# A new order of the work on each engine inside the layer stacks of an eight-core transformer kernel

**Trace summary.** The page is one execution under the profiler, slowest core; times in us unless marked ns, Lnnn a source line. Parts: engine busy times, 40 slices in busy tenths (PEclk is TensorE's granted clock), DMA queues, the critical chain, the costliest instruction groups (busy, mean ns, idle before and its releaser), DMA issues. The chain is left out here.

```text
span 3274.3 us, 95297 instructions; the slowest of 8 cores (3246.8 to 3274.3 us)
## 1 busy us (share of the span) xinstructions
PE 2792.1 (85%) x39408; PEld 1876.9 (57%) x39408; DVE 2122.0 (65%) x3947; ACT 1693.9 (52%) x3013; POOL 1415.4 (43%) x1532
## 2 busy tenths in 40 slices
PE   6986899898989987899878888989898779858985
PEld 2444677666767764243356666766676534435773
DVE  5744776777777762977267777777777377254535
ACT  3354566666666652255556666666666434412221
POOL 1004766676776651000086767676766200022310
PEclk9897988999999996699879999999999889977876
DMA  1003222222222221000032223222322120010000
GB/s 49 2 2 97 61 67 75 66 76 79 75 73 74 61 61 44 1 2 1 32 92 62 73 69 84 77 82 64 90 54 61 42 65 1 5 63 7 2 2 7
DMA packets 88725, 163.48 MB, mean 50 GB/s; under 512 B 21092, under 2 KB 23599, under 8 KB 86888
## 3 DMA queue, kind: packets, MB, share of 16 engines
q1 hardware_dynamic: 88296, 157.40, 16.9%
HBM read 55.84 MB, written 0.52 MB: 17 GB/s over the span
## 5 line engine op out<-in xcount | busy, mean ns | idle before, releaser
L694 POOL TENSOR_TENSOR f_t<-f_t 128x512 f32<-128x512 f32 x384 | 489.6, 1275 | 396.3 <-DVE f_t L560 395.5
L1338 ACT ACTIVATE h_e<-banks 128x1024 f32<-128x1024 f32 (+1 forms) x288 | 281.7, 978 | 319.3 <-PE banks L1240 231.6
L708 POOL TENSOR_TENSOR f_qn<-f_t,f_rn 128x512 f32<-128x512 f32 x384 | 400.6, 1044 | 16.0
L1355 DVE TENSOR_REDUCE h_nm<-banks 128x1 f32<-128x512 f32 (+3 forms) x640 | 359.1, 603 | 69.6 <-PE banks L1278 42.3
L291 PE MATMUL banks<-c_ident,f_qn 128*128 128x128 f32 x1536 | 252.9, 289 | 103.1 <-ACT f_pt L464 92.4
L578 DVE TENSOR_REDUCE f_nm<-banks 128x8 f32<-128x512 f32 x192 | 132.4, 690 | 321.4 <-PE banks L309 321.2
L451 ACT COPY f_vt<-banks 128x512 f32<-128x512 f32 x192 | 112.9, 588 | 414.3 <-PE banks L284 413.8
L557 DVE TENSOR_TENSOR f_t<-banks,f_lt 128x512 f32<-128x512 f32 x384 | 259.9, 677 | 33.6 <-ACT f_sq L434 17.5
L291 PEld LDWEIGHTS banks<-c_ident,f_qn 128*128 128x128 f32 x1536 | 166.0, 143 | 200.9 <-issue 121.7
L1278 PE MATMUL banks<-h_ks,h_qs 128*128 128x512 bf16 (+3 forms) x640 | 244.8, 402 | 29.2 <-DVE h_nm L1355 15.4
L560 DVE TENSOR_TENSOR f_t<-banks,f_lt 128x512 f32<-128x512 f32 x384 | 261.3, 681 | 0.0
(11 more groups left out here) (256 smaller groups left out, 6034.6 us busy)
## 6 DMA issues: line engine op xcount, KB each, us to landing
f_v<-f_vt SPq DMA_DIRECT2D x576, 128.0 KB, 2.4
f_v<-f_vt SPq DMA_DIRECT2D x384, 64.0 KB, 2.0
f_wraw<-in_f_wa SPq DMA_DIRECT2D x60, 256.0 KB, 3.0
f_w<-in_f_w SPq DMA_DIRECT2D x12, 533.0 KB, 4.2
f_wo<-in_f_wo SPq DMA_DIRECT2D x12, 512.0 KB, 7.2
h_stack<-in_h_stack SPq DMA_DIRECT2D x3, 1536.0 KB, 8.5
f_k<-in_f_wa SPq DMA_DIRECT2D x2, 1536.0 KB, 7.8
h_tab<-in_h_tab SPq DMA_DIRECT2D x2, 1024.0 KB, 6.6
```

What stands on the lines that cost most here:

```text
L694: nc.gpsimd.tensor_tensor(T3[:, n % 3, :], T1[:, n % 2, :], T2[:, n % 2, :], ALU.add).then_inc(S["t3_done"], 1)
L708: nc.gpsimd.tensor_tensor(QN[:, m % 2, :].rearrange("p (h d) -> p h d", d=DH), T3[:, m % 3, :].rearrange("p (h d) -> p h d", d=DH), RN[:, ...
L1338: nc.scalar.activation(E[:, n % EBUF, :, :, c0:FT], ps[:, :, :, c0:FT], ACT.Exp, scale=scale).then_inc(S["exp_done"], 1)
L1355: nc.vector.tensor_reduce(out=NM[:, cq % 2, k, qt, h:h + 1], in_=ps[:, 0:w], axis=AX, op=ALU.max, negate=True).then_inc(S["job_done"], 1)
```

**Starting point.**

| quantity | value |
|---|---|
| runs | 3260.3, 3264.12, 3276.07 us |
| profiled execution | 3276.38 us, span 3274.3 us on the slowest core |
| busy over the span | TensorE 85%, VectorE 65%, ScalarE 52%, GpSimd 43% |
| 700 to 1150 us (inside the first stack) | TensorE busy 403.08 us, VectorE 338.47, ScalarE 292.66, GpSimd 307.42; granted TensorE clock 1.00 |
| slots in that stretch (first rotation, L557) | 94 |
| ScalarE, mean of one there | exponential L428 642 ns; squares L434 596 ns; copies of a bank L451 588 ns, L458 587 ns, L464 581 ns; squared rest L477 417 ns |

**Task.**

```python
def attn_layer(x, Wqkv, qs, ksc, Wo):
    q, k, v = split(x @ Wqkv)                       # 3 x 1024 columns, per head below
    q = l2norm(q) * qs; k = l2norm(k) * ksc
    q = q * cos * scale + rotate_half(q) * sin * scale
    k = k * cos * inv + rotate_half(k) * sin * inv
    ...
    attn = softmax(where(mask, -max, q k^T * 8))    # 32 queries by 64 keys per window
    return concat_heads(attn @ v) @ Wo

def ffn_layer(x, g, bln, W1, b1, W2, b2):
    xn = layernorm(x) * g + bln
    a, gate = split(xn @ W1 + b1)                   # 2 x 341 columns
    return a * gelu(gate) @ W2 + b2

for i in range(6):
    x = attn_layer(shift_tokens(x), ...) + x
    x = ffn_layer(shift_tokens(x), ...) + x
```

**Change tried.** The constants move some jobs by a slot. In a slot TensorE now begins with scores (even) or values (odd), then transposed weights (even) or value rows (odd), then the next projection, the output projection and the feed-forward's products, and last the transposed queries or keys. `turn_free` looks for the last use of the bank in the new order. ScalarE does the exponential first, and the three gelus of a chunk lie between its copies in one slot, the third behind the squares. On GpSimd the softmax weights' scaling moves from the head of a slot to the end of the slot before. The engines' operations and their sizes are the same.

```diff
-NORM_AT, TURN_AT, VALUES_AT, SCORES_AT, PT_AT, OUT_AT = 2, 3, 4, 8, 11, 15
-MEAN_AT, GATES_AT, GATED_AT, DOWN_AT = 20, 25, 26, 27
+NORM_AT, TURN_AT, VALUES_AT, SCORES_AT, PT_AT, PV_AT, OUT_AT = 2, 3, 5, 8, 10, 11, 15
+MEAN_AT, GATES_AT, GATED_AT, DOWN_AT = 20, 24, 25, 26
...
 turn_free
+            for slot in range(n, n - 4, -1):
+                if slot < n and 0 <= slot - TURN_AT < BLOCKS:
+                    return eng.wait_ge(S["qkev_done"], slot - TURN_AT + 1)
+                if (slot < n or second) and value_job(slot) is not None:
+                    return eng.wait_ge(S["vev_done"], value_job(slot) + 1)
+                if (slot < n or second) and group_job(slot, PT_AT) is not None:
+                    return eng.wait_ge(S["ptev_done"], group_job(slot, PT_AT) + 1)
...
 TensorE
                 for n in range(SLOTS):
+                    if group_job(n, SCORES_AT) is not None:
+                        scores(group_job(n, SCORES_AT))
+                    if group_job(n, PV_AT) is not None:
+                        values(group_job(n, PV_AT))
                     if value_job(n) is not None:
                         value_rows(n, value_job(n))
                     if group_job(n, PT_AT) is not None:
                         turn_weights(n, group_job(n, PT_AT))
                     if n + 1 < BLOCKS:
                         project(n + 1)
-                    if group_job(n, SCORES_AT) is not None:
-                        scores(group_job(n, SCORES_AT))
-                    if 0 <= n - TURN_AT < BLOCKS:
-                        turn_queries_keys(n, n - TURN_AT)
...
                             what(j)
-                    if group_job(n, PT_AT) is not None:
-                        values(group_job(n, PT_AT))
+                    if 0 <= n - TURN_AT < BLOCKS:
+                        turn_queries_keys(n, n - TURN_AT)
...
 ScalarE
                 for n in range(SLOTS):
-                    for what, at in ((rstd, MEAN_AT + 2), (gelu, GATES_AT + 1)):
...
+                    j, q = divmod(n - GATES_AT - 1, 8)
+                    hidden_at = j if q == 0 and 0 <= j < STEPS // 2 else None
                     if group_job(n, SCORES_AT + 1) is not None:
                         weigh(group_job(n, SCORES_AT + 1))
...
+                        rstd(j)
...
+                        shifted_rest(j)
+                    if group_job(n, 2) is not None:
+                        inverse_norms(group_job(n, 2))
+                    if hidden_at is not None:
+                        gelu(hidden_at, 0)
+                    k, q = divmod(n - PV_AT - 2, 4)
+                    if q == 0 and 0 <= k < STEPS:
+                        keep_outputs(k)
                     if value_job(n) is not None:
                         keep_values(value_job(n))
                     if group_job(n, PT_AT) is not None:
                         keep_weights(group_job(n, PT_AT))
-                    if group_job(n, 2) is not None:
-                        inverse_norms(group_job(n, 2))
+                    if hidden_at is not None:
+                        gelu(hidden_at, 1)
                     if n + 1 < BLOCKS:
                         squares(n + 1)
...
                         squared_rest(j)
...
+                    if hidden_at is not None:
+                        gelu(hidden_at, 2)
                     if 0 <= n - TURN_AT < BLOCKS:
                         keep_queries_keys(n - TURN_AT)
-                    k, q = divmod(n - PT_AT - 3, 4)
-                    if q == 0 and 0 <= k < STEPS:
-                        keep_outputs(k)
...
 GpSimd
                 for n in range(SLOTS):
-                    if group_job(n, SCORES_AT + 2) is not None:
-                        normal_weights(group_job(n, SCORES_AT + 2))
                     if n < BLOCKS:
                         add_rotated(n)
...
                         normalise(n - NORM_AT)
+                    if group_job(n, SCORES_AT + 1) is not None:
+                        normal_weights(group_job(n, SCORES_AT + 1))
```

More of the change, by code:

```diff
@@ L186, in turn_free @@
         def turn_free(eng, n, second):
[L189 to L200, removed]
+            for slot in range(n, n - 4, -1):
[5 more added lines that the diff above has]
+                    return eng.wait_ge(S["ptev_done"], group_job(slot, PT_AT) + 1)
+        SLOTS = BLOCKS + DOWN_AT + 3
         with nc.Block() as block:
@@ L348, in out_project @@
                         pe.wait_ge(S["y_done"], 2 * k)
-                    left = (4 * k + OUT_AT - GATED_AT - 1) // 8 + 1
+                    left = (4 * k + OUT_AT - GATED_AT) // 8 + 1
                     if left > 0:
@@ L487, in shifted_rest, with gelu @@
                     nc.scalar.activation(XN[:, :], XC[:, :], ACT.Identity, bias=CC[:, j // CHUNKS % 2, 1:2]).then_inc(S["xn_done"], 1)
[L489 to L495, removed]
+                def gelu(j, f):
+                    n = FCH[f][1]
+                    if f == 0:
+                        act.wait_ge(S["g_ps"], j + 1)
+                    nc.scalar.activation(GL[0:n, f, :], hidden(f), ACT.Gelu,
+                                         bias=CC[0:n, j // CHUNKS % 2, 5 + f:6 + f]).then_inc(S["gl_done"], 1)
+                    if f == 2:
+                        nc.scalar.preload_act_table_set(LN_EXP)
                 nc.scalar.preload_act_table_set(LN_EXP)
@@ L501, in _ @@
                 for n in range(SLOTS):
-                    for what, at in ((rstd, MEAN_AT + 2), (gelu, GATES_AT + 1)):
-                        j, q = divmod(n - at, 8)
-                        if q == 0 and 0 <= j < STEPS // 2:
-                            what(j)
+                    j, q = divmod(n - GATES_AT - 1, 8)
+                    hidden_at = j if q == 0 and 0 <= j < STEPS // 2 else None
                     if group_job(n, SCORES_AT + 1) is not None:
                         weigh(group_job(n, SCORES_AT + 1))
+                    j, q = divmod(n - MEAN_AT - 2, 8)
+                    if q == 0 and 0 <= j < STEPS // 2:
+                        rstd(j)
+                    j, q = divmod(n - MEAN_AT - 3, 8)
+                    if q == 0 and 0 <= j < STEPS // 2:
+                        shifted_rest(j)
[6 more added lines that the diff above has]
+                        keep_outputs(k)
                     if value_job(n) is not None:
@@ L518, in _ @@
                         squared_rest(j)
-                    j, q = divmod(n - MEAN_AT - 3, 8)
-                    if q == 0 and 0 <= j < STEPS // 2:
-                        shifted_rest(j)
+                    if hidden_at is not None:
+                        gelu(hidden_at, 2)
                     if 0 <= n - TURN_AT < BLOCKS:
                         keep_queries_keys(n - TURN_AT)
-                    k, q = divmod(n - PT_AT - 3, 4)
-                    if q == 0 and 0 <= k < STEPS:
-                        keep_outputs(k)
                     if split_piece(n) is not None:
```

**After the run.** Change in run time: +4.4%.

| | before | after |
|---|---|---|
| median of all runs, measured side by side | 3270.1 us | 3441.42 us |
| ratio, after to before (95% interval) | | 1.0445 (1.0409 to 1.0482) |
| profiled execution | 3276.38 us, span 3274.3 | 3414.74 us, span 3412.8 |
| granted TensorE clock, mean of the 8 cores | 0.915 | 0.882 |
| slots (first rotation) in 700 to 1150 us | 94 | 87 |

In some executions the cores of one die run at a lower granted clock whatever the kernel is; the medians include such executions, the ratio does not, and it says about 145 us slower. The forecast was 3270 us (3195 to 3335).

A forecast was written before the change was run, and what follows sets the result against it. TensorE sets the pace in both layer stacks; per eight slots 4.8 us of new waits against 4.7 or 4.8 us removed, times 48 rounds, plus a few us for VectorE: likeliest 3270 us, range 3195 to 3335.

The forecast's parts named there:

- The transposes' waits for the shared bank go: TensorE's transposes in the layer stacks: waits for ScalarE's bank copies vanish, about 4.9 us saved per eight slots.
- The gated product will wait 3.4 us for the third gelu, behind a ScalarE chain of 6.0 us: Gelu's slot: ScalarE's chain takes 6.0 us, TensorE has 2.57 us of work meanwhile, a new wait of 3.4 us.
- The variance's product will wait about 1.4 us: Variance's slot: the product waits for squares and squared rest behind the projection, a new wait of about 1.4 us.
- VectorE's lateness: VectorE's gate and rotations start later after the new gelu wait; a few us added to the whole time.
- 4.8 us given, 4.7 or 4.8 us taken, so within some 5 us of nothing: TensorE per eight slots: new waits against removed ones, times 48 rounds, leave the kernel's time within some 5 us.
- 4.9 less 0.2: Saving per eight slots: 4.9 us of transpose waits, less 0.2 us where the short projection does not cover a copy.
- If ScalarE reaches the gelus half a slot earlier, 3175 us: Gelu's slot, strongest way to the other side: 2 us of the 3.4 us wait vanish, 48 times, about 3175 us.

**Why the prediction was wrong.**

The main cause is TensorE's granted clock. Inside the first stack a round of eight slots took 38.36 us before and 41.81 us after, 3.45 us more. From 700 to 1150 us the clock was 1.00 before and 0.93 after: about 60 of the 450 us run at half clock, so 30 us of work are lost, 2.75 us a round, or 132 us over the 48 rounds; the kernel became about 145 us slower (ratio 1.0445). The change had put two new waits in place of many short ones: the gated product's for the third gelu, and the variance's product's for ScalarE's squared rest. With idle products (matmuls whose result nobody reads) in both, the waits stayed as long as they were (3.52 us on average from the product before the gelu's wait to the product behind it, with and without them; 2.86 and 2.91 us at the variance's), but the clock stayed at 1.00, a round took 39.11 us, and the ratio was 1.007. So at full clock the exchange of many short waits for two long ones costs 0.75 us a round, and the clock makes the rest of the 3.45.

That is shown for the two waits together, not for each alone: with the gelu's wait alone filled, the clock fell more often behind the other (7 of 11 times instead of 3) and the ratio was 1.025. Summed over both stacks, in slices of 2 us, the work lost to the lower clock is 34 us before, 160 after and 39 with both waits filled on core 0 (62, 163 and 31 on the slowest core, whose losses before all lie outside the stretch). The length of the waits counts too: with ScalarE's copy of the attention outputs moved back to the end of its slot, which makes both about 0.9 us shorter, the ratio was 1.0057 although 44 of the 450 us were still at half clock.

Point by point:

- "The transposes' waits for the shared bank go": right. 45.3 us in the stretch became 0.8 us.
- "The gated product will wait 3.4 us for the third gelu, behind a ScalarE chain of 6.0 us": right in its mechanism, and near in its number, in part by luck. The chain took 6.0 us only in 4 of 11 rounds, where it holds a cast of 0.5 us that the sum left out; in the others it took 5.5 us, since its operations overlap a little at their ends. TensorE idled 2.9 to 3.5 us, 3.1 on average.
- "The variance's product will wait about 1.4 us": too small; 27.7 us over 11 times, 2.5 us. The chain was priced as if the exponential ahead of it started at once. In the trace it waits for VectorE in that slot in all 11 rounds, 1.4 to 1.9 us each (1.38 us before 836.12, ended by the scores less their maxima): VectorE has staged a chunk of the next layer shortly before. The forecast had put VectorE's lateness at a few us in all. This term is 1.1 us a round too small, 53 us over 48 rounds by itself; but the whole exchange, at full clock, cost only 0.75 us a round.
- "4.8 us given, 4.7 or 4.8 us taken, so within some 5 us of nothing": this step failed. (By its own terms, 4.9 less 0.2, 4.7 us were given; that is not what made it fail.) Each wait was priced at its own length, as if TensorE's work behind it went on at the pace of the rows, all of which came from a stretch at clock 1.00. The many short waits that the change removed, at most 1.1 us each, never lowered the clock there; the two long ones that replaced them did. Idle time in few long pieces cost more than its length. The waits themselves came to about 5.7 us against 4.9 saved; with the 2.75 us of the clock the account is 3.5 or 3.6 us a round, and 3.45 were measured.
- "If ScalarE reaches the gelus half a slot earlier, 3175 us": it did not; the chain was 5.5 to 6.0 us long.

The Trainium skill ("TensorE: Matmul & The Clock Gate", section "HAM oscillation — how this bites in real kernels") describes this for waits on DMA: a wait in every turn of a loop throttles the engine anew, so each piece of work starts cold. The trace agrees for the gelu's wait, with a fall of the clock in 11 of 11 turns (here the engine waits for ScalarE), and only in part for the variance's, with a fall in 3 of 11.

A second reading, from the traces alone (no run tests it): before the change ScalarE did its two table loads and three gelus in one block (3.8 us, 828.39 to 832.20), and TensorE did not notice, since it had 5.3 us of work (gate products, values, value rows, projection, scores, 827.59 to 832.93) between two uses of the shared bank:

```profile
827.59 1.46 PE L370 MATMUL banks<-f_xn,f_w 128*128 128x256 f32 x6
...
832.93 0.63 PE L291 MATMUL banks<-c_ident,f_qn 128*128 128x128 f32 x4
...
830.90 1.28 ACT L495 ACT_TABLE_LOAD   x1
832.20 0.59 ACT L451 COPY f_vt<-banks 128x512 f32<-128x512 f32 x1
```

The even spacing that removed the short waits also removed that run: now the product that needs the gelus comes 2.57 us of work after the transposes from which ScalarE's chain starts.

**What to carry to other kernels.**

Price a new wait on TensorE in two parts: its length, and the work that follows it at half clock if the wait is long. Here one wait of 2.9 to 3.5 us and one of 2.3 to 2.8 us in a round cost another 2.75 us a round in this way, about 2.1 us for each of the 14 falls in the stretch; waits up to 1.1 us cost nothing beyond their length. Where a long wait can't be avoided, products that nobody reads, into a bank that is free, can give back that second part; here they took the ratio from 1.0445 to 1.007. And when work is spread evenly to remove short waits, look for the long block on another engine that the uneven order had hidden.

**What the runs showed of the hardware.**

The granted clock fell behind waits of quite different length: behind each wait of 2.9 to 3.5 us, behind some of 2.0 to 2.8 us, and, with ScalarE's output copy moved to the end of its slot, behind two of four waits of 1.8 us. The longer wait is not always the one with the fall: in the changed kernel the waits of 2.42 us were followed by a fall and those of 2.7 us were not, and with the copy moved, waits of 2.02 us with and without a fall stand in the same stretch. So the length of one wait alone does not settle it. Filling both waits, so that of the longest, 3.45 us, only 0.6 us were idle, was enough to keep the level at 1.00 through the whole stretch. And TensorE's 13 idle products ahead of the gated product cost nothing that the trace shows: 3.84 us against 3.85 us from the product before the wait to the product behind it.
